# The unbanded attention stage rewritten: an instruction order for each engine, denominators inverted in token order, splits and normalization on ScalarE

## Reference, cut to the stage that is changed

The kernel computes a two-layer network on 2048 tokens of width 256. The change touches the second layer's cross attention, the LayerNorm behind it, and the routing of its result to the 64 experts.

## Time and profile before

| what | before |
|---|---|
| median of 3 runs | 3932.52 us (3931.17 to 3938.28) |
| the profiled execution: own time, span | 3929.12 us, 3927.3 us |
| granted PE clock, mean | 0.922 |
| busy over the whole span: PE, DVE, ACT, POOL | 85%, 63%, 48%, 50% |
| row maxima of the stage (128 instructions of 1.21 us) | from 3096.3 to 3400.0 us |
| first and last exponential of the stage | 3122.1 and 3428.2 us |
| busy from 3030 to 3480 us: PE, DVE, ACT, POOL | 290.1, 299.0, 185.0, 239.3 us |

### The profile page before, as it was taken

One profiled execution on the slowest core, in us unless ns is written; L12 is line 12 of the kernel. 1 busy time (PEld: TensorE's weight loads), 2 busy tenths in 40 slices (PEclk: granted clock), 3 DMA queues, 4 the chain that ended last, 5 costly groups with the idle time before them and its releaser, 6 DMA issues. The chain is left out here.

```text
span 3927.3 us, 101274 instructions
## 1 busy us (share of the span) xinstructions
PE 3329.1 (85%) x37378; PEld 2262.1 (58%) x37378; DVE 2490.3 (63%) x4568; ACT 1895.6 (48%) x5073; POOL 1978.9 (50%) x2832
## 2 busy tenths in 40 slices
PE   8998799684499999999999999999996388869990
PEld 6776466453266666666666666666664144446650
DVE  4554466232477777777777777777774488735446
ACT  1111355310366666666666666666663155535550
POOL 2332432131265566556665556655563456557772
PEclk9999899886699999999999999999997598879995
DMA  2000644101211121111111111111110555356655
GB/s 76 13 13 9 140 114 95 50 16 34 56 38 49 44 55 47 38 52 46 51 46 38 49 47 52 46 38 49 45 41 31 128 146 140 109 183 212 210 162 200
DMA packets 240752, 295.75 MB, mean 75 GB/s; under 512 B 59684, under 2 KB 204776, under 8 KB 233608
## 3 DMA queue, kind: packets, MB, share of 16 engines
q1 hardware_dynamic: 221864, 254.49, 22.9%
q0 software_dynamic: 18432, 34.96, 2.5%
HBM read 172.81 MB, written 132.12 MB: 78 GB/s over the span
## 5 line engine op out<-in xcount | busy, mean ns | idle before, releaser
L1845 PE MATMUL head_ring<-gd_xT,head_w 128*128 128x512 f32 x1024 | 520.1, 632 | 22.4 <-POOL head_eye L2278 19.7
L2253 POOL TENSOR_TENSOR head_V<-head_V,gd_ones 128x512 bf16<-128x512 f32 x128 | 133.0, 1040 | 477.0 <-DVE head_V L2126 477.0
L1332 POOL DMA_INDIRECT ytok<-exp_y,exp_cur x256 | 251.5, 983 | 123.7 <-issue 72.4
L2101 DVE SCALAR_TENSOR_TENSOR head_cb_V<-head_ring,head_taps,head_cb_V 128x504 f32<-128x504 f32 (+2 forms) x384 | 280.0, 730 | 12.1 <-ACT head_cb_V L1990 7.5
L1845 PEld LDWEIGHTS head_ring<-gd_xT,head_w 128*128 128x128 f32 x1024 | 181.9, 198 | 161.1 <-issue 131.1
L1964 PE MATMUL head_by<-head_wo,head_ogT 128*128 128x256 f32 x1024 | 257.9, 395 | 9.4 <-issue 6.1
L1854 PE MATMUL head_ring<-head_w,gd_xT 128*128 128x256 f32 x1024 | 256.7, 394 | 2.2 <-DVE head_cb_V L2101 2.2
L2132 DVE TENSOR_TENSOR head_Xs<-head_bx,head_join 128x512 bf16<-128x512 f32 x320 | 220.0, 688 | 59.5 <-PE head_bx L1886 53.0
L1964 PEld LDWEIGHTS head_by<-head_wo,head_ogT 128*128 128x128 f32 x1024 | 186.6, 192 | 40.0 <-issue 14.6
L2027 ACT CAST head_Tt<-head_btt 128x512 bf16<-128x512 f32 x320 | 191.3, 598 | 35.6 <-PE head_btt L1894 34.1
L1854 PEld LDWEIGHTS head_ring<-head_w,gd_xT 128*128 128x128 f32 x1024 | 184.8, 190 | 34.3 <-DVE head_cb_V L2101 2.6
(11 more groups left out here) (353 smaller groups left out, 9150.6 us busy)
## 6 DMA issues: line engine op xcount, KB each, us to landing
xbuf<-head_blank SPq DMA_DIRECT2D x64, 552.0 KB, 4.2
exp_xg<-xbuf SPq DMA_DIRECT2D x64, 552.0 KB, 5.2
head_gi<-scan SPq DMA_DIRECT2D x64, 256.0 KB
ytok<-head_blank SPq DMA_DIRECT2D x64, 256.0 KB, 4.4
sum_yg<-ytok SPq DMA_DIRECT2D x16, 1024.0 KB, 7.0
moe_w<-moe_w SPq DMA_DIRECT2D x32, 384.0 KB, 3.3
cb_Q<-qd SPq DMA_DIRECT2D x48, 192.0 KB
cb_K<-kd SPq DMA_DIRECT2D x48, 192.0 KB
```

What stands on the lines that cost most here:

```text
L1332: pool.indirect_dma_start(ytok, bass.IndirectOffsetOnAxis(ap=cur[i % AHEAD][s][:, b:b + 1], axis=0), y[i % RESULTS][s][:, b, :], None, bou ...
L1845: last = pe.matmul(b[:, :], w[:, c, FEAT[what]], xT[:, c, n % UNITS * N:n % UNITS * N + N], start=c == 0, stop=c == DC - 1)
L2101: dve.scalar_tensor_tensor(out=out, in0=by_seq(bank_of(f, n))[:, :, 0:SEQ - s], scalar=taps[:, TAP[f], KS - 1 - s:KS - s], in1=out, op0=AL ...
```

```diff
-def stage_xattn(nc, src, dst, ctxt, qd, kd, A, banded, rows=None, xbuf=None, early_weights=None):
...
+def stage_cross(nc, src, ctxt, qd, kd, rows, xbuf, early_weights, A):
...
+    SLOTS, RING, GROUP, LAG = 4, 8, 4, 32
...
+    SP_PLAN = {"fetch": -8, "spread": -36, "gather": -15, "place": 27}
+    PE_PLAN = {"mid": 13, "turn": 25, "sort": 52, "back": 55, "logits": 64, "number": 75}
+    ACT_PLAN = {"cast0": -44, "cast1": -42, "cast2": -40, "mid": 14, "turn": 26, "unload": 50, "apply": 59, "exp": 66}
+    DVE_PLAN = {"ratio": 53, "close": 56, "ntop": 65, "choose": 67, "number": 76}
+    POOL_PLAN = {"sub0": -43, "sub1": -41, "tops": 18, "rstd": 57, **{f"send{k}": 78 + 2 * k for k in range(CHOSEN)}}
+    FLIPPED = 3
...
+    def head(n):
+
+        j = n % H
+        return j // 8 * 8 + j % 4 * 2 + j // 4 % 2
...
+                    elif what == "sort":
+                        pe.wait_ge(oraw_ready, since(n + 1))
+                        take((oT_ready, since(n + 1)))
+                        for a in range(2):
+                            for i in range(QB):
+                                k = (2 * i + a) * P
+                                last = pe.transpose(misc[:, k:k + P], oraw[n % 2][:, a, i * P:i * P + P], ident[:, :])
+                        last.then_inc(sort_filled, 1)
+                    elif what == "back":
+                        pe.wait_ge(oT_ready, since(n + 1))
+                        take((ln[n % 2].r, START + n // 2 + 1))
+                        for i in range(QB):
+                            last = pe.transpose(misc[:, i * P:i * P + P], oT[n % 2][:, i * P:i * P + P], ident[:, :])
+                        last.then_inc(back_filled, 1)
...
+                        act.activation(prob[n % RING][:, :, :].rearrange("p i k -> p (i k)"), score[n % 2][:, :], ACT.Exp, scale=SCALE)\
+                           .then_inc(prob_ready, 1)
+                    elif what.startswith("cast"):
...
+                        act.copy(part[u][:, i, :, :], rest[u][:, :, :] if i else xc[:, n, :, :]).then_inc(cast_ready, 1)
...
+                    elif what == "apply":
+                        act.wait_ge(ln[u].r, START + n // 2 + 1)
+                        act.wait_ge(shift_ready, since(n + 1))
+                        act.activation(rows.row[:, n, 0:T], r[u][:, :], ACT.Identity, bias=shift[u][:, :], scale=rstd[u][:, :])\
+                           .then_inc(ln[u].out, 1)
...
+                    elif what == "ratio":
+                        by_head = misc[:, :].rearrange("p (h e) -> p h e", e=2 * DH)
+                        dve.wait_ge(sort_filled, since(n + 1))
+                        dve.reciprocal(rden[u][:, :].unsqueeze(2), by_head[:, :, DH:DH + 1]).then_inc(rden_ready, 1)
+                        dve.wait_ge(rden_ready, since(n + 1))
+                        dve.wait_ge(back_filled, since(n - 1))
+                        dve.tensor_tensor(oT[u][:, :].rearrange("p (h d) -> p h d", d=DH), by_head[:, :, 0:DH],
+                                          rden[u][:, :].unsqueeze(2).broadcast_to([P, QB * H, DH]), ALU.mult).then_inc(oT_ready, 1)
+                    elif what == "close":
+                        dve.wait_ge(back_filled, since(n + 1))
+                        if n >= 2:
+                            dve.wait_ge(ln[u].out, START + n // 2)
+                        dve.scalar_tensor_tensor(out=r[u][:, :], in0=misc[:, 0:T], scalar=gamma[:, :], in1=xc[:, n, 0, :],
+                                                 op0=ALU.mult, op1=ALU.add).then_inc(ln[u].r, 1)
+                        norm_stats(dve, ln[u], [r[u][:, :]], [st[u][:, :]], [mv[u][:, :]], waiter[u], n // 2, 1)
...
+                    if what.startswith("sub"):
+                        i = int(what[3:])
+                        pool.wait_ge(cast_ready, START + n * PARTS + i + 1)
+                        pool.wait_ge(cast_ready, since((n - 1) * PARTS))
+                        pool.wait_ge(sub_ready, since(n * (PARTS - 1) + i))
+                        pool.tensor_tensor(rest[u][:, :, :], rest[u][:, :, :] if i else xc[:, n, :, :], part[u][:, i, :, :], ALU.subtract)\
+                            .then_inc(sub_ready, 1)
...
-    c["queue_base"] = np.tile((512 * np.arange(64) + 1).astype(np.float32), (P, 1))
+    c["queue_base"] = np.tile((Rows.TOP - Rows.CAP * np.arange(Rows.E)).astype(np.float32), (P, 1))
```

More of the change, by code:

```diff
@@ L359 @@
     WIDTH = RANKS + E // 4
+    TOP = 2 * E * CAP
     def __init__(self, m):
@@ L389, in stage_xattn @@
             "place": 22, "unload": 45, "sort": 47, "invert": 48, "ratio": 50, "wo": 54, "ct": 57, "close": 58, "store": 61}
-    if not banded:
-        plan.update({"flip": 67, "logits": 70, "choose": 72, "number": 75, **{f"send{k}": 77 + 2 * k for k in range(Rows.K)}})
     def timeline():
-        for g in range(plan["prepare"], UNITS + max(plan.values()) - H + 1):
+        for g in range(plan["prepare"], UNITS + plan["store"] - H + 1):
             if 0 <= g < UNITS:
@@ L415, in stage_xattn @@
         early, loads = [], [(ident[:, :], "ident"), (perm[:, :, :].rearrange("p a c -> p (a c)"), "perm")]
[L416 to L439, removed]
@@ new lines, in stage_banded @@
+        w = {name: m.sb(name, [P, P]) for name in ("xa_wq", "xa_wk", "xa_wv", "xa_wo", "xa_wct")}
+        bias = {name: m.sb(name, [P, 1]) for name in ("xa_bq", "xa_bk", "xa_bo", "xa_bct")}
+        bq = m.sb("bq", [P, 1])
+        bv = m.sb("bv", [P, P])
+        band, band16 = m.sb("band", [P, QB * KW]), m.sb("band16", [P, QB * KW], BF16)
+        for name, t in (*w.items(), *bias.items()):
+            (early if name in ("xa_wq", "xa_wk", "xa_bq", "xa_bk") else loads).append((t[:, :], name))
@@ L440, in stage_xattn @@
+        loads += [(bv[:, :], "xa_bv"), (band[:, :], "band")]
+        z, gated = ([m.sb(f"{name}{u}", [P, T]) for u in range(2)] for name in ("z", "gated"))
         x, c = m.sb("x", [P, TILES, T]), m.sb("c", [P, TILES, T])
@@ L534, in _ @@
                         s = t % SLOTS
-                        if t == TILES - 1 and not banded:
-                            early_weights(sp)
                         sp.wait_ge(topT_ready, since(t + 1))
                         sp.dma_start(Q[s][NEAR:FULL, :, :], topT[t % 2][:, :]).then_inc(top_in[s], 16)
-                    elif what == "store" and banded:
+                    elif what == "store":
                         u = t % 2
@@ L542, in _ @@
                         sp.dma_start(dst[t * P:t * P + P, :], y[u][:, :]).then_inc(stored[u], 16)
[L543 to L548, removed]
+                for u in range(2):
+                    sp.wait_ge(stored[u], START + TILES // 2 * 16)
             @block.tensor
             def _(pe):
-                if banded:
-                    pe.wait_ge(early_in, START + 16 * len(early))
+                pe.wait_ge(early_in, START + 16 * len(early))
                 held = None
                 for what, n in timeline():
-                    if what == "prepare" and banded:
+                    if what == "prepare":
                         pe.wait_ge(x_in[n], START + 32)
@@ L639, in _ @@
                         held = (o_ready, since(n + 1))
-                    elif what == "wo" and banded:
+                    elif what == "wo":
                         pe.wait_ge(o_ready, since(n + 1))
@@ L645, in _ @@
                         held = (z_ready, since(n + 1))
-                    elif what == "ct" and banded:
+                    elif what == "ct":
                         pe.wait_ge(gated_ready, since(n + 1))
@@ L651, in _ @@
                         held = (ln[n % 2].r, START + n // 2 + 1)
[L652 to L675, removed]
             @block.scalar
             def _(act):
-                if banded:
-                    act.wait_ge(early_in, START + 16 * len(early))
-                    act.activation(bq[:, :], bias["xa_bq"][:, :], ACT.Copy, scale=SCALE).then_inc(bq_ready, 1)
-                    act.wait_ge(bq_ready, START + 1)
+                act.wait_ge(early_in, START + 16 * len(early))
+                act.activation(bq[:, :], bias["xa_bq"][:, :], ACT.Copy, scale=SCALE).then_inc(bq_ready, 1)
+                act.wait_ge(bq_ready, START + 1)
                 for what, n in timeline():
@@ L686, in _ @@
                         act.wait_ge(split_step, since((n - 1) * SPLITS))
-                        if banded:
-                            act.wait_ge(qk_filled, since(n + 1))
-                            act.activation(qk[u][:, 0, :], misc[:, 0:T], ACT.Identity, bias=bq[:, :], scale=SCALE)
-                            act.activation(qk[u][:, 1, :], misc[:, T:2 * T], ACT.Identity, bias=bias["xa_bk"][:, :]).then_inc(qk_ready, 1)
-                        else:
-                            act.wait_ge(x_in[n], START + 32)
-                            act.activation(qk[u][:, 0, :], x[:, n, :], ACT.Copy, scale=SCALE)
-                            act.copy(qk[u][:, 1, :], c[:, n, :]).then_inc(qk_ready, 1)
```

(81 more changed lines are left out.)

410 lines of the change are left out of this document (368 added, 42 removed).

## The result

| what | before | after |
|---|---|---|
| median (lowest to highest of 5 runs) | 3936.76 us (3931.17 to 3942.76) | 3892.05 us (3886.46 to 3893.07) |
| ratio after to before, 95% interval | | 0.9885 (0.9871 to 0.99) |
| span of the profiled execution | 3927.3 us | 3889.9 us |
| first and last exponential of the stage | 3122.1, 3428.2 us | 3132.0, 3392.3 us |
| first matmul of the next stage | 3475.2 us | 3437.0 us |

The kernel is 44.7 us faster by the medians. The two profiled executions differ by 37.4 us, and 38.2 us of it is there when the next stage starts its matmuls; from there to the end both take the same time within 1 us (452.1 and 452.9 us).

The account below looks back on a forecast made before the run. The prediction took DVE as tightest before and PE as the bound after, at 15.7 us of work a tile. Going from 19.0 to about 17 us in 16 tiles saves 32 us: 3901 us, range 3884 to 3921 us.

Parts of the forecast that it names:

- DVE is the tightest engine, and 2.6 us less of it a tile frees PE: Changed stage: DVE busy 35.78 of 40 us; the change takes at least 2.6 us a tile, leaving about 14.3 us.
- the largest term: DVE, each tile: two reciprocals of 0.948 and 0.930 us give way to one of 32 columns, about 0.2 us.
- a copy of 0.405 us beside two other small ones: DVE, each tile: a copy of 0.405 us and two other small ones were counted among the work removed.
- PE then bounds the stage at 15.7 us of work, about 17 us a tile: Changed stage: PE becomes the bound at 15.7 us of work; waits remain, so about 17 us a tile, from 19.0.
- The six transposes: PE, each tile: six transposes replace eight permutation matmuls, for perhaps 0.3 us more work.
- ACT can bear the casts: ACT, busy 22.48 of 40 us, takes three casts of 0.6 us each for two copies and a 0.4 us normalization.
- The contrary case: ACT's casts between exponentials and shared-bank turns delay PE: 0.8 us lost a tile, 3945 us; slower had chance 0.05.
- Start and tail stay within 2 us: Stage's start and tail: longer score-pass distance and the turn back cost what shorter splits and routing give, within 2 us.

## Why the prediction was right, and where its reasons were not

The prediction was 3901 us, 32 us less, for a kernel that came out at 3892.05 us, 44.7 us less. Direction and rough size were right; the reason given covers only part of it.

**The main cause.** In the kernel before, DVE did two pieces of work in each tile that PE had to wait for. The first is the numbering of the routed rows: eight instructions, during which no row maxima were taken and both pairs of score banks stayed full. It took 3.7 us in six of the eight tiles from 3170 to 3319 us, and PE stopped for 2.05 us behind it; it took 3.1 us in the other two, and PE stopped for 1.4 us. The second is the two inversions of 0.94 us ahead of the product that the shared bank `misc` waits for; in those other two tiles PE stopped for 2.27 us there. Behind seven of the eight stops of 2 us or more from 3160 to 3360 us, PE's granted clock was 0.5, that is 1.2 GHz, for 3.4 to 17.1 us: 31 us at half clock between 3240 and 3360 us by the granted clock of 0.87 (0.13 / 0.5 of 120 us). An estimate from these rows: the half clock cost at most 15.6 us of the 120, and the six stops over 0.8 us add up to 11.5 us; the 876 matmuls of the window would take 21.6 us less at the pace of the changed kernel. The change shortens both pieces, to 1.2 us and to one inversion of 0.344 us; the clock in that window is 1.00, and a tile takes 16.8 us instead of 20.0 to 23.8 us. With the shorter expert choice alone the old kernel gained 25 us (3909.18 against 3934.55 us), with the inversions alone cut short 19 us (3914.45 against 3933.58 us), with both 49 us (3885.70 against 3934.55 us), as much as the whole change. That the lowered clock follows from the stops is read from their order in time, in most but not all cases; no run changed the clock and left the stops.

**"DVE is the tightest engine, and 2.6 us less of it a tile frees PE."** Half right. PE did wait for DVE. But the amount was not the limit: 1.94 us of DVE work a tile added to the changed kernel in eight pieces cost 9 us in all, while 1.75 us a tile added in one block ahead of the product cost 53 us, with DVE busy for only 77 of 120 us in the profiled execution. The step that failed was to read a busy share of 89% in a window as a limit, and to subtract durations from it. The waits of 2.1 us in the list of waits, and the granted clock of 0.93 beside them, pointed to stops and their aftermath.

**The terms.** The two inversions were taken as the largest term, and the expert choice as "a copy of 0.405 us beside two other small ones". The runs put it the other way round: 25 us for the choice, 19 us for the inversions. The sum of durations itself came out well: DVE's 14.3 us a tile were 13.9 us (98.95 of 120 us at 16.8 us a tile), though the inversion of 32 columns took 0.344 us instead of the 0.2 us taken, and ACT's normalization 0.596 us instead of 0.4 us. The mean of 0.405 us hid that the copy's median was 0.184 us and its longest 0.881 us. On the timeline it takes 0.88 us from 3235.20 us, while POOL subtracts (3234.90 to 3236.06 us); the product ahead of it takes 0.70 us while POOL casts (3234.19 to 3234.81 us). Both end within 0.1 us of POOL's instruction. In the last eight tiles, where no split on POOL falls on the block (row maxima are still taken in four of them), the eight instructions of the block take 1.8 to 1.9 us instead of 3.1 to 3.7 us, and PE's stop behind them is gone. So about half of the block was stretch beside POOL's splits, and the casts moved to ACT may have been a second way to the same gain; no run moved them alone. After the change the address and weight products take at most 0.232 and 0.275 us. With the shorter choice alone, POOL's casts still in place, the block took up to 1.9 us and the stop was gone too.

The Trainium skill, "SBUF — State Buffer", section "SBUF: two separate sides", says that DVE and GpSimd share one pair of ports under an exclusive lock, which blocks instructions of DVE with two SBUF inputs while GpSimd reads SBUF, and instructions of DVE in a two-port mode while GpSimd works. The overlap of the product with the cast agrees; whether the copy ran in a two-port mode no run here shows.

**The clock was left out of the sum.** The prediction worked with 15.7 us of PE work a tile and did not ask at which clock; the window it was read from had a granted clock of 0.93. The Trainium skill, "TensorE: Matmul & The Clock Gate", section "HAM oscillation — how this bites in real kernels", says that idle gaps of PE throttle its clock to half and that the matmuls behind them start slow; in this case seven of eight stops of 2.0 to 2.3 us are followed by half clock, and where no stop exceeded 0.82 us (the changed kernel, 3144 to 3394 us) it stayed full. The length of a stop alone does not tell what follows: with the inversions alone cut short three of eight stops of 2.05 us had no half clock behind them, and with both pieces shortened two of six stops of 0.95 us had.

**"PE then bounds the stage at 15.7 us of work, about 17 us a tile."** The number held: 17.0 us on average over the 15 intervals. The start was higher than the 19.0 us that the prediction took: by the same intervals it was 19.5 us, so that a tile gained 2.5 us and not 2, and this is most of what lies between the forecast's 32 us and the 38.2 us between the profiled executions. The work was smaller than read, since the 15.7 us were partly taken at half clock: 106.14 of 120 us at 16.8 us a tile is 14.9 us. The six transposes do not cost 0.3 us more a tile: they take 10.1 + 6.8 = 16.9 us in the whole stage, where the permutations, in part at half clock, took 18.2 us.

**"ACT can bear the casts."** Held: 83.58 of 120 us busy, exponentials of 0.605 us, and PE's waits for ACT stay at 0.6 us. The contrary case, 0.8 us lost a tile to the casts and the turns in the shared bank, did not come; but it was close in kind. With the offsets put back as near to the old ones as the steps allow, the same instructions took 3968.03 us; PE then stopped in each tile for 2.2 us for ACT's normalization and for 1.4 to 2.1 us for its copy of `V`. So the new instructions need offsets that fit them, and since the old kernel reaches the whole gain at its own offsets, the new ones are no source of gain over it.

**"Start and tail stay within 2 us."** Held in sum, and by luck, since the parts have opposite signs. The first cast of row maxima comes 1.1 us later, the 15 intervals are 36.8 us shorter, and from the last tile's maxima to the next stage it is 70.9 us instead of 73.4 us; together this is the 38.2 us. Inside the start more moved: the first exponential comes 9.9 us later (3132.0 instead of 3122.1 us), and the interval from the second to the third tile is 24.0 us, in which PE waits 5.6 us for the gathered `K`. Two parts of the change can be behind this, the four more units between the two score passes and the second tile's split being written out before the first is gathered back; no run separates them. The first five intervals still add up to 87.4 us against 91.2 us. The old kernel with both pieces shortened starts sooner; its median is 6 us below the changed kernel's, which the spread of their runs does not tell apart (3880.83 to 3888.10 against 3886.46 to 3893.07 us). Whether gathering the first tile earlier would win something was not tried.

## What to carry to other kernels

Where engines work in order and PE is fed through two buffers, look in the timeline for the longest block of another engine between two instructions that free a buffer, and for PE stops of 2 us with a lowered clock behind them; that block is worth shortening or splitting before the engine's total is. Expect a second stop behind the first one: here PE waited at it in every tile only when the first was gone. Group means hide stretched instructions: read minimum, median and maximum of small ones that run beside POOL, and compare tiles in which POOL is busy with tiles in which it is not. When instructions are replaced, their offsets have to be set anew, since the same instructions with offsets one unit apart where they needed more took 76 us longer here.

## What the runs showed of the hardware

Stops of PE of 2.0 to 2.3 us were followed by half clock in seven of eight cases between 3160 and 3360 us before the change, for 3.4 us in the mildest and 17.1 us in the longest; with the inversions alone cut short in five of eight. With the long inversions in one block half clock filled about 14 of 23.9 us a tile in the profiled execution of 3996 us. An inversion on DVE takes 0.94 us for 128 columns, 0.344 us for 32 and 0.24 us for 16. DVE instructions with medians of 0.18 to 0.23 us took 0.6 to 1.1 us while POOL cast or subtracted in SBUF; the block of eight they belong to took 3.1 to 3.7 us beside such work and 1.8 to 1.9 us without it. Beside the issue of an indirect DMA by POOL the picture is mixed: the address product took 0.59 us beside one (3233.14 to 3234.18 us) and 0.22 us beside another (3377.31 to 3378.35 us), both before the change.
